# Attention and a mixture of experts in one kernel: the combining of heads moved into the FFN block, loads moved ahead, loops written out, the shared expert split 4 and 4

## The chip, the cores and the metric

The kernel runs on one core of one Trainium2 chip. The metric is the device time of one execution. Before the change its median over 3 runs is 3548.7 us (3544.81 to 3550.03).

## The reference

The input x is 2 x 2048 tokens of 256 numbers. Four blocks follow, each added to x: causal attention, an FFN, full attention with an extra term in its scores, and the same FFN again with the same weights.

```python
x = x + attn_a(layernorm(x))      # 16 heads of 16, causal, softmax, output product, biases
x = x + ffn(layernorm(x))
x = x + attn_b(layernorm(x))      # scores = q.k + q_stp.cross(k3, v3), q_stp = q Wqs', k3 = k Wks', v3 = v Wvs'
x = x + ffn(layernorm(x))

def ffn(flat):                    # 4096 tokens
    probs = softmax(flat @ router_w + router_b)             # 8 experts
    weights = probs of the 2 largest, 0 for the others
    shared_out = gelu(flat @ sw1 + sb1) @ sw2 + sb2         # 256 -> 512 -> 256
    expert_out[e] = gelu(flat @ rw1[e] + rb1[e]) @ rw2[e] + rb2[e]
    return shared_out + sum_e weights[e] * expert_out[e]
```

## The kernel before

Layer A is the causal attention and the first FFN, layer B the other attention and the same FFN code. Tokens are held as 32 tiles of 128 (`NT`), or 8 groups of 512 (`NG`, with `GT` = 4 tiles). A group's additions to X go in two pairs of tiles. A layer goes through four functions, each one block in which every engine has its own written list of instructions; between blocks all engines meet. Inside a block the order on each engine is the order of the code, and semaphores order the engines against each other. SP issues nearly all DMAs, in the order of its code.

**`project`** (L348) normalises each group, turns it (transposes it on TensorE), and computes q, k and v. q and k, and in layer B the extra rows, are written as three bf16 pieces of decreasing size to buffers `PC` (`NPC`, L352: 4 in A, 6 in B) and stored to DRAM; V stays in SBUF. The helper `groups` (L386) runs six of the eight groups in a loop of three iterations on every engine and writes the last two out.

**`units`** (L660) goes through the 32 pairs of batch and head, written out. For a unit SP loads its pieces of q and k into `QS` and `KS`, three buffers each (`SETS`), whose extra rows VectorE sets to one (L1012). TensorE makes scores twice, once to find each row's maximum (VectorE, L1032), once transposed for the exponential (ScalarE, L996), which is multiplied by V and a column of ones (L936). The head's output and its sums go to DRAM (`heads`). At the start SP (L816) and ScalarE (L980) load units 0 and 1. The reciprocals of the sums of batch 0 are made at units 17 and 18 (`FIRST_SUMS` is 17) and stored as `shares`.

**`combine`** (L1087) is a block of its own. For each group SP loads half the heads and half the shares at a time, four loads, into one of three buffers (`NB`). GpSimd and VectorE multiply one half each by its shares (L1132, `scale`), TensorE multiplies by the output weights (L1148), VectorE adds the result to X and takes each tile's statistics (L1174). The sums of batch 1 are loaded, inverted (L1162) and stored as shares after two groups have been issued. At its end come the 32 aggregates of the statistics.

**`experts`** (L1181) begins with the root of all variances on ScalarE, their reciprocal and 32 normalisations on VectorE into `XN`. TensorE turns each group (L1375), ScalarE copies it to `xT`, SP stores the normalised tokens to DRAM (L1337), and the router's product follows groups 3 and 7 (L1383). Then the router runs on VectorE from L1598 on: biases, exponential, the two best experts, a prefix product (`prefix`, L1423) that gives each token a slot, and from it, in four chunks, marks (`mark`) and products (`list_slots`, L1430) that turn slots into lists of tokens. `index` (L1689) makes the indices for the gathers, `choose` the two weights of every token and each tile's expert. Beside the router TensorE works through the shared expert: `shared_up` (L1401), a Gelu on ScalarE into `hTs` (L1544), `shared_down` (L1413), and `add_pair` on VectorE. `HALVES` (L1185) says which groups go ahead of the expert loop (0 to 4) and which after it (5 to 7). The two PSUM buffers `YP` hold a pair each, so `shared_down` waits for the addition two pairs back. TensorE's order between the router and the loop is written at L1473 to L1494.

The expert loop has 71 tiles of 128 slots. `tile_loop` (L1280) gives each engine 16 iterations of four tiles and writes out the last seven; VectorE takes its first four ahead of the loop. A tile is: gather (GpSimd), two transposes (L1440), copy, up-projection (L1450), copy, four transposes (L1459), four Gelus (L1557), down-projection (L1469), addition of the bias, store of its rows to `y_rows`.

Behind the loop each token fetches its two rows back, and VectorE joins them to X (`join`, `combine_tile`, L1742 and L1745), while TensorE does the shared expert's last groups; `add_pair` for these stands between the joins at places given by a list. Layer A then takes statistics and 32 aggregates (L1805) for the next normalisation; layer B stores the tokens.

## Time and profile before

| | us |
| --- | --- |
| median of 3 runs | 3548.7 |
| profiled execution | 3547.71 |
| its span | 3545.70 |
| TensorE busy | 3323.4 (94% of the span) |
| VectorE busy | 2676.9 (75%) |
| ScalarE busy | 2086.7 (59%) |
| GpSimd busy | 482.2 (14%) |
| mean granted clock of TensorE | 0.969 of full speed |

The stages lie in the span so: setup to 54.8; layer A: `project` to 161.9, `units` to 978, `combine` and normalising to 1059.6, router to 1134.9, expert loop to 1441.2, tail to 1496.8; layer B: `project` to 1648.9, `units` to 3032.7, `combine` and normalising to 3115, router to 3190, expert loop to 3496.3, tail to 3545.7.

The rows further down come from one profiled execution. PE is TensorE's products and PEld its loading of weights, DVE is VectorE, ACT is ScalarE, POOL is GpSimd and SPq is SyncE's queue of DMA issues; L1450 is a line of the kernel. PEclk is the granted clock of TensorE, 1.00 for full speed. DMA is the mean busy share of the core's 16 DMA engines. A row of a table by stretches has the stretch, its length, the busy time and number of instructions of PE, PEld, DVE, ACT and POOL, then PEclk, DMA share and GB/s. A row in order of time has start, busy time, engine, line, operation, out<-in and the number merged into it.

### The profile page before, as it was taken

Reading aid. Unit: us, or ns where it says so; the run is one execution under the profiler, and the core shown is the slowest. Engines: PE = TensorE matmul, PEld = TensorE weight load, DVE = VectorE, ACT = ScalarE, POOL = GpSimd, SP = SyncE. Lnnn points to the kernel's source line nnn. Section 1 sums busy time; section 2 is a strip of 40 time slices with the busy share of each in tenths; the row PEclk is TensorE's granted clock in tenths of the full one; section 3 lists DMA queues with packets and bytes.
Section 4 is the critical chain, followed back from the end, with each engine's and each line's share of the span. In section 5 each row is a group of like instructions: output and inputs, shape, how many; then the busy total and the mean of one; then the engine's idle time right before and its main releaser. Section 6 shows DMA issues by size and latency. Waiting matters only on the chain. (4 is left out here: it accounts for less than half of the span.)

```text
span 3545.7 us, 114915 instructions
## 1 busy us (share of the span) xinstructions
PE 3323.4 (94%) x47180; PEld 2439.3 (69%) x47181; DVE 2676.9 (75%) x5431; ACT 2086.7 (59%) x2835; POOL 482.2 (14%) x805
## 2 busy tenths in 40 slices
PE   4799999999969999797999999999999999599998
PEld 3467777777646666442788888887888888466665
DVE  4699999999755222676999999999999999462224
ACT  2557777777712333174777777777777778223332
POOL 1000000000011654000000000000000000105541
PEclk7989999999989999897999999999999999899999
DMA  5711111111240112364001100001101100311115
GB/s 167 250 59 57 48 60 57 48 57 49 66 159 13 63 62 62 119 208 151 28 30 36 36 30 30 30 30 31 32 30 34 37 30 9 110 57 56 63 62 166
DMA packets 194859, 241.20 MB, mean 68 GB/s; under 512 B 31976, under 2 KB 160104, under 8 KB 194152
## 3 DMA queue, kind: packets, MB, share of 16 engines
q1 hardware_dynamic: 172548, 195.82, 17.2%
q0 software_dynamic: 13632, 37.24, 3.3%
q8 instruction: 352, 5.77, 0.7%
q10 hardware_dynamic: 8228, 1.56, 0.2%
q14 instruction: 99, 0.81, 0.1%
HBM read 128.36 MB, written 105.64 MB: 66 GB/s over the span
## 5 line engine op out<-in xcount | busy, mean ns | idle before, releaser
L1032 DVE TENSOR_REDUCE mxB<-MB 128x1 f32<-128x512 f32 x2048 | 1327.2, 689 | 9.3 <-PE MB L877 8.4
L996 ACT ACTIVATE PRB<-SB 128x1024 f32<-128x1024 f32 x1024 | 1046.8, 1026 | 310.9 <-PE SB L877 309.6
L877 PE MATMUL MB<-KSB,QSB 114*32 114x512 bf16 x8192 | 968.4, 387 | 22.4 <-DMA KSB<-kx_pieces 21.4
L877 PE MATMUL SB<-QSB,KSB 116*32 116x512 bf16 x8192 | 710.4, 380 | 0.0
L936 PE MATMUL OB<-PRB,VhB 128*32 128x256 f32 x8192 | 705.9, 380 | 0.9 <-ACT OsbB L988 0.7
L996 ACT ACTIVATE PRA<-SA 128x1024 f32<-128x1024 f32 (+1 forms) x576 | 562.4, 978 | 232.4 <-PE SA L877 230.0
L1032 DVE TENSOR_REDUCE mxA<-MA 128x1 f32<-128x512 f32 x768 | 504.5, 686 | 60.5 <-PE MA L877 46.9
L877 PE MATMUL MA<-KSA,QSA 96*32 96x512 bf16 (+3 forms) x5120 | 479.3, 356 | 29.9 <-DMA KSA<-k_pieces 19.1
L877 PEld LDWEIGHTS MB<-KSB,QSB 114*32 114x32 bf16 x8192 | 367.4, 95 | 133.1 <-DVE mxB L1032 38.8
L936 PEld LDWEIGHTS OB<-PRB,VhB 128*32 128x32 f32 x8192 | 396.0, 111 | 72.4 <-issue 13.5
L877 PEld LDWEIGHTS SB<-QSB,KSB 116*32 116x32 bf16 x8192 | 370.2, 98 | 75.4 <-ACT PRB L996 6.9
L877 PE MATMUL SA<-QSA,KSA 98*32 98x512 bf16 (+3 forms) x5120 | 375.5, 348 | 0.0
L936 PE MATMUL OA<-PRA,VhA 128*32 128x256 f32 (+1 forms) x5376 | 356.3, 339 | 1.4 <-ACT OsbA L988 1.4
L877 PEld LDWEIGHTS MA<-KSA,QSA 96*32 96x32 bf16 x5120 | 181.8, 96 | 121.0 <-DVE mxA L1032 40.0
L936 PEld LDWEIGHTS OA<-PRA,VhA 128*32 128x32 f32 x5376 | 209.1, 110 | 47.2 <-ACT PRA L996 2.4
L1029 DVE CUSTOM_DVE_ANT_0 maskedA<-MA,laterA 128x128 f32<-128x128 f32 (+3 forms) x512 | 240.2, 483 | 1.7
L877 PEld LDWEIGHTS SA<-QSA,KSA 98*32 98x32 bf16 x5120 | 172.4, 97 | 43.7 <-ACT PRA L996 2.5
L1557 ACT ACTIVATE XN_allB<-eTB,b 128x128 f32<-128x128 f32 x284 | 81.0, 368 | 202.1 <-PE eTB L1459 202.1
L1557 ACT ACTIVATE XN_allA<-eTA,b 128x128 f32<-128x128 f32 x284 | 80.9, 368 | 202.1 <-PE eTA L1459 202.1
L783 POOL CAST nmpB<-nmB 128x8 bf16<-128x8 f32 x64 | 12.1, 190 | 1293.4 <-DVE nmB L1040 1293.4
L1751 DVE COPY XN_allA<-eUPA 128x512 f32<-128x512 f32 x71 | 49.1, 691 | 133.3 <-PE eUPA L1450 133.3
L1751 DVE COPY XN_allB<-eUPB 128x512 f32<-128x512 f32 x71 | 49.1, 691 | 133.1 <-PE eUPB L1450 133.1
(329 smaller groups left out, 3800.3 us busy)
## 6 DMA issues: line engine op xcount, KB each, us to landing
QSA<-q_pieces SPq DMA_DIRECT2D x32, 384.0 KB
QSB<-q_pieces SPq DMA_DIRECT2D x32, 384.0 KB
KSA<-k_pieces SPq DMA_DIRECT2D x31, 384.0 KB
KSB<-k_pieces SPq DMA_DIRECT2D x31, 384.0 KB
XN_allA<-y_rows SPq DMA_DIRECT2D x32, 256.0 KB, 2.9
XN_allB<-y_rows SPq DMA_DIRECT2D x32, 256.0 KB, 3.9
q_pieces<-PCA SPq DMA_DIRECT2D x16, 384.0 KB, 3.0
k_pieces<-PCA SPq DMA_DIRECT2D x16, 384.0 KB, 3.2
```

The costliest lines, as they stand in the source:

```text
L783: nc.gpsimd.tensor_copy(nmp[pos][:, 0, :], nm[pos][:, :]).then_inc(s["nm_link"], 1)
L877: last = nc.tensor.matmul(out[32 * j:32 * j + 32, :], weights[:, 32 * j:32 * j + 32], moving, start=start, stop=stop)
L936: last = nc.tensor.matmul(out, Vh[um][:, kt, :], moving, start=kt == 0, stop=kt == last_kt[hf, j])
L996: nc.scalar.activation(PR[(u * NS + x) % NP][:, lo:], SP_[x % 2][:, lo:], ACT.Exp)\
L1029: last = nc.vector.tensor_tensor_reduce(masked[e % 2][:, 0:w], scores_in, later[:, G - w:], 1.0, LOWEST, ALU.add, ALU.max, out)
L1032: last = nc.vector.tensor_reduce(out, scores_in, AX.X, ALU.max)
L1557: last = nc.scalar.activation(hT[k % 2][:, m, :], HP[k % 2][:, m * P:(m + 1) * P], ACT.Gelu, bias=big["b1"][:, bass.ds(e, 1), m:m + 1].rea ...
L1751: nc.vector.tensor_copy(hs[k % 2], UP[k % 2][:, :]).then_inc(s["hs_ready"], 1)
```

## The change

- `attention` and `combine` are gone. A new function `layer` holds V, the first unit's two buffers and the semaphores through the whole layer, and calls `project`, `units` and `experts`.
- In `project` the loops are written out, `NPC` is 5 in both layers, VectorE sets the ones of the first unit's K buffer at its start, and after group 6 SP waits for the stores of batch 0 and loads unit 0. ScalarE's load at the start of `units` and one of VectorE's three settings to one there are gone.
- GpSimd multiplies its half of groups 0 and 1 ahead of its number tables, the others behind them.
- In `units`, at unit 20 (`FIRST_SUMS + 3`), SP loads the heads and shares of groups 0 and 1 into space of V that is no longer used.
- `experts` begins with the combining. It has four buffers of heads: two in V, two in the last half of `XN` for groups 2 and 3, and groups 4 to 7 use the first two again. SP issues the loads of heads for groups 2 and 3, ScalarE their shares. Statistics, aggregates, root, reciprocal and normalising go group by group, and the normalising moves from VectorE to ScalarE, with a factor and an offset (`nmr`, minus mean times reciprocal). SP stores the tokens of group g - 4 behind the loads of group g.
- TensorE's order up to the router is new: the combining product of group g, then the turning of group g - 2; the router's product for groups 0 to 3 ahead of the turning of group 6, two of the shared expert's products of group 0 ahead of the turning of group 7; all four of group 1 ahead of `prefix`.
- The shared expert is split 4 and 4, `index` stands ahead of `choose`, and the places of `add_pair` among the joins are new. In layer A 24 of the 32 aggregates come ahead of the last addition but one. The second half of `xT` and both `hTs` lie in V.
- The expert loop is written out on every engine.

```diff
+        loaded = [sem(f"qk_loaded{tag}{i}") for i in range(SETS)]
+        heads_in = [sem(f"heads_in{tag}{i}") for i in range(max(HEAD_BUFFER) + 1)]
+        with ExitStack() as pairs_st:
+            first = [sb(f"{n}S{tag}0", [P, S], BF16, pairs_st) for n in "QK"]
+            project(nc, tag, causal, big, scratch, V, first, loaded[0], wo_in, sb, pb, sem)
+            units(nc, tag, causal, big, scratch, V, first, loaded, shares_out, o_out, heads_in, sb, pb, sem, side_loads)
+        experts(nc, tag, big, scratch, out, V, wo_in, shares_out, o_out, heads_in, sb, pb, sem, ffn_loaded)
+def load_unit(eng, scratch, u, pair, done, extra):
+    b, h = u // H, u % H
+    for side, buf in zip("qk", pair):
+        eng.dma_start(buf[0:PIECE_ROWS, :], scratch[side][b, :, h * HD:(h + 1) * HD, :]).then_inc(done, 16)
+        if extra:
+            eng.dma_start(buf[PIECE_ROWS:PIECE_ROWS + 6 * C3, :], scratch[side + "x"][b, :, h * C3:(h + 1) * C3, :])\
+                .then_inc(done, 16)
...
+HEAD_BUFFER = (0, 1, 2, 3, 0, 1, 0, 1)
+HEAD_USE = (0, 0, 0, 0, 1, 1, 2, 2)
+HEAD_WORDS = 2 * KD * G
...
+def load_heads(eng, scratch, tag, g, words, done, what="as"):
+    heads, shares = scratch["heads" + tag], scratch["shares" + tag]
+    both = head_buffer(words)
+    b, t0 = g // (NG // B), (g % (NG // B)) * G
+    for kk in range(KD):
+        u = b * H + kk * (H // KD)
+        if "a" in what:
+            eng.dma_start(both[:, 0, kk, :], heads[u:u + H // KD, 0:HD, t0:t0 + G]).then_inc(done, 16)
+        if "s" in what:
+            eng.dma_start(both[:, 1, kk, :], shares[u:u + H // KD, t0:t0 + G].unsqueeze(1)
+                          .to_broadcast([H // KD, HD, G])).then_inc(done, 16)
...
-    NPC = NI
+    NPC = 5
...
-        def groups(eng):
-            with eng.Fori(0, NG // 2 - 1) as i:
-                for par in range(2):
-                    yield i, par, 2 * i + par, True
-            for par in range(2):
-                yield NG // 2 - 1, par, NG - 2 + par, par == 0
+        def groups():
+            for g in range(NG):
+                yield g % 2, g, g + 1 < NG
         @block.vector
         def _(dve):
+            nc.vector.memset(first_pair[1][PIECE_ROWS:, :], 1.0).then_inc(ones_made, 1)
...
+                if g == NG - 2:
+                    for n in range(NPC):
+                        sp.wait_ge(stored[n], STORED * (len(range(n, NI * NG // B, NPC)) + 1))
+                    sp.wait_ge(ones_made, 1)
+                    load_unit(sp, scratch, 0, first_pair, first_loaded, extra)
...
+                if u == FIRST_SUMS + 3:
+                    sp.wait_ge(s["vh_ready"], U // B + 1)
+                    sp.wait_ge(shares_out, 16)
+                    for g in range(2):
+                        load_heads(sp, scratch, tag, g, V[:, g * HEAD_WORDS:(g + 1) * HEAD_WORDS], heads_in[HEAD_BUFFER[g]])
...
     again = out is None
-    HALVES = (range(0, 5), range(5, NG))
+    HALVES = (range(0, 4), range(4, NG))
...
-        xT = sb(f"xT_all{tag}", [P, KD, T], F32, st)
-        hTs = [sb(f"hTs{tag}{i}", [P, HT, G], F32, st) for i in range(2)]
+        xT = [sb(f"xT_all{tag}", [P, T], F32, st), V[:, T:2 * T]]
+        hTs = [V[:, i * HT * G:(i + 1) * HT * G].rearrange("p (m t) -> p m t", t=G) for i in range(2)]
...
+        head_words = [V[:, 0:HEAD_WORDS], V[:, HEAD_WORDS:2 * HEAD_WORDS], flat[:, 3 * HEAD_WORDS:], flat[:, 2 * HEAD_WORDS:3 * HEAD_WORDS]]
+        sums = run[0][:, :, :].rearrange("p t e -> p (t e)")
...
-        def tile_loop(eng, emit, ahead=0):
-            for i in range(ahead * TURN):
-                emit(i, i % TURN)
-            with eng.Fori(ahead, ST // TURN - 1) as j:
-                for k in range(TURN):
-                    emit(TURN * j + k, k)
-            for i in range(ST // TURN * TURN - TURN, ST):
+        def heads_wait(eng, g):
+            eng.wait_ge(heads_in[HEAD_BUFFER[g]], 16 * 2 * KD * (HEAD_USE[g] + 1))
+        def scale(eng, nc_eng, g, kk, done):
+            heads_wait(eng, g)
+            both = head_buffer(head_words[HEAD_BUFFER[g]])
+            nc_eng.tensor_tensor(both[:, 0, kk, :], both[:, 0, kk, :], both[:, 1, kk, :], ALU.mult).then_inc(done, 1)
+        def tile_loop(emit):
+            for i in range(ST):
                 emit(i, i % TURN)
...
+            sp.dma_start(sums, sums_of(heads, 1)).then_inc(s["sums_in"], 16)
+            for g in (2, 3):
+                load_heads(sp, scratch, tag, g, head_words[HEAD_BUFFER[g]], heads_in[HEAD_BUFFER[g]], "a")
+            sp.wait_ge(s["shares_made"], 1)
+            sp.dma_start(sums_of(shares, 1), sums).then_inc(shares_out, 16)
+            sp.wait_ge(shares_out, 32)
             xn_view = scratch["xn"].rearrange("(t p) d -> p t d", p=P)
-            for g in range(NG):
+            def put_normalised(g):
                 sp.wait_ge(s["xn_ready"], GT * (g + 1))
                 sp.dma_start(xn_view[:, g * GT:(g + 1) * GT, :], XN[:, g * GT:(g + 1) * GT, :]).then_inc(s["xn_stored"], 16)
+            for g in range(4, NG):
+                last_use = max(n for n in range(g) if HEAD_BUFFER[n] == HEAD_BUFFER[g])
+                sp.wait_ge(s["out_ready"], 2 * (last_use + 1))
+                load_heads(sp, scratch, tag, g, head_words[HEAD_BUFFER[g]], heads_in[HEAD_BUFFER[g]])
+                put_normalised(g - 4)
+            for g in range(4, NG):
+                put_normalised(g)
             sp.wait_ge(s["xn_stored"], 16 * NG)
...
+            pe.wait_ge(wo_in, 16)
+            def combined_heads(g):
+                pe.wait_ge(s["scaled_pool"], g + 1)
+                pe.wait_ge(s["scaled_dve"], g + 1)
+                both = head_buffer(head_words[HEAD_BUFFER[g]])
+                for pair in range(PAIRS):
+                    n = PAIRS * g + pair
+                    if n >= 2:
+                        pe.wait_ge(s["out_read"], n - 1)
+                    for t in (2 * pair, 2 * pair + 1):
+                        for kk in range(KD):
+                            last = nc.tensor.matmul(UP[n % 2][:, t % 2 * D:(t % 2 + 1) * D],
+                                                    both[:, 0, kk, t * P:(t + 1) * P], big["WO"][:, kk, :],
+                                                    start=kk == 0, stop=kk == KD - 1)
+                    last.then_inc(s["out_ready"], 1)
+            def turn(g):
...
-            shared_up(1, every[0:3])
+            for g in range(NG):
+                combined_heads(g)
+                if g >= 2:
+                    turn(g - 2)
+            logits(0)
+            turn(NG - 2)
+            pe.wait_ge(s["out_read"], PAIRS * NG)
+            shared_up(0, every[0:2])
+            turn(NG - 1)
+            logits(1)
+            turn_logits(0)
+            turn_logits(1)
+            shared_up(0, every[2:])
+            shared_up(1, every)
             prefix()
...
             shared_down(0)
             shared_up(2, every)
             list_slots(0)
@@ -1484,9 +1484,7 @@
             list_slots(2)
             shared_down(2)
             list_slots(3)
-            shared_up(4, every)
             shared_down(3)
-            shared_down(4)
...
         def _(act):
-            nc.scalar.activation(big["std"][:, :], big["mv"][:, :, 1], ACT.Sqrt, bias=big["eps"][:, :])\
-                .then_inc(s["root_done"], 1)
             act.sem_inc(s["xT_ready"], 2 * KD)
             act.sem_inc(s["xgT_ready"], 2)
             act.sem_inc(s["hT_ready"], 2)
-            for g in range(NG):
+            act.wait_ge(shares_out, 16)
+            for g in (2, 3):
+                load_heads(act, scratch, tag, g, head_words[HEAD_BUFFER[g]], heads_in[HEAD_BUFFER[g]], "s")
+            def root(g):
+                act.wait_ge(s["mv_ready"], g + 1)
+                nc.scalar.activation(big["std"][:, g * GT:(g + 1) * GT], big["mv"][:, g * GT:(g + 1) * GT, 1], ACT.Sqrt,
+                                     bias=big["eps"][:, :]).then_inc(s["std_done"], 1)
+            def normalise(g):
+                act.wait_ge(s["nmr_ready"], g + 1)
+                for t in range(g * GT, (g + 1) * GT):
+                    nc.scalar.activation(XN[:, t, :], X[:, t * D:(t + 1) * D], ACT.Identity, bias=big["nmr"][:, t:t + 1],
+                                         scale=big["rstd"][:, t:t + 1]).then_inc(s["xn_ready"], 1)
...
+            for g in range(NG):
+                if g >= 2:
+                    copy_turned(g - 2)
+                root(g)
+                if g == NG - 1:
+                    copy_rows(0)
+                normalise(g)
+            copy_turned(NG - 2)
+            copy_turned(NG - 1)
+            copy_rows(1)
             act.wait_ge(s["ls_ready"], 1)
             nc.scalar.activation(pr[:, :, :], lg[:, :, :], ACT.Exp).then_inc(s["e_done"], 1)
...
+            for g in range(2):
+                scale(dve, nc.vector, g, 1, s["scaled_dve"])
+            dve.wait_ge(s["sums_in"], 16)
+            nc.vector.reciprocal(sums, sums).then_inc(s["shares_made"], 1)
+            for g in range(NG):
+                for n in range(PAIRS * g, PAIRS * (g + 1)):
+                    dve.wait_ge(s["out_ready"], n + 1)
+                    xs = X[:, 2 * n * D:2 * (n + 1) * D]
+                    nc.vector.tensor_tensor(xs, UP[n % 2][:, :], xs, ALU.add).then_inc(s["out_read"], 1)
+                dve.wait_ge(s["out_read"], PAIRS * (g + 1))
+                tiles = slice(g * GT, (g + 1) * GT)
+                for t in range(g * GT, (g + 1) * GT):
+                    nc.vector.bn_stats(big["stats"][:, t, :], X[:, t * D:(t + 1) * D]).then_inc(s["c_measured"], 1)
+                dve.wait_ge(s["c_measured"], GT * (g + 1))
+                for t in range(g * GT, (g + 1) * GT):
+                    last = nc.vector.bn_aggr(big["mv"][:, t, :], big["stats"][:, t, :])
+                last.then_inc(s["mv_ready"], 1)
+                if g + 2 < NG:
+                    scale(dve, nc.vector, g + 2, 1, s["scaled_dve"])
+                dve.wait_ge(s["std_done"], g + 1)
+                nc.vector.reciprocal(big["rstd"][:, tiles], big["std"][:, tiles]).then_inc(s["rstd_done"], 1)
+                dve.wait_ge(s["rstd_done"], g + 1)
+                nc.vector.scalar_tensor_tensor(big["nmr"][:, tiles], big["mv"][:, tiles, 0], -1.0, big["rstd"][:, tiles],
+                                               ALU.mult, ALU.mult).then_inc(s["nmr_ready"], 1)
             dve.wait_ge(s["numbers"], 5)
             nc.vector.tensor_copy(ramp_b[:, :], ramp[:, :]).then_inc(s["preset"], 1)
             nc.vector.tensor_copy(code_b[:, :, :], code[:, :, :]).then_inc(s["preset"], 1)
@@ -1728,8 +1769,8 @@
             add_pair(2)
             add_pair(3)
             mark(3)
+            index()
             choose()
-            index()
...
-            for k, upto in zip(pairs, (5, 6, 10, 11, 12, 14)):
+            for k, upto in zip(pairs, (3, 4, 8, 9, 12, 13, 14, 15)):
                 for n in range(joined, upto):
                     join(n)
                 joined = upto
+                if again and k == NG * PAIRS - 2:
+                    aggregate(0, EARLY_TILES)
                 add_pair(k)
             dve.wait_ge(s["sh_added"], NG * PAIRS)
```

## Rows read from the trace of the kernel before

**Rows 1.** Table by stretches of layer A, from the end of the units to the loop.

```profile
978.40:991.10 12.70, 0.00 (x0) 0.01 (x1) 0.69 (x1) 0.00 (x0) 1.76 (x1) 0.53 0.45 139
991.10:1038.00 46.90, 35.14 (x128) 27.80 (x128) 27.52 (x56) 0.00 (x0) 11.91 (x7) 0.87 0.41 148
1038.00:1059.60 21.60, 14.47 (x104) 10.56 (x105) 13.52 (x69) 11.69 (x21) 0.75 (x5) 0.84 0.61 201
1059.60:1134.90 75.30, 73.78 (x308) 49.37 (x307) 50.23 (x110) 16.09 (x23) 4.03 (x4) 1.00 0.06 20
```

**Rows 2.** Instructions in order of time, TensorE, up-projections (start, us, instruction).

```profile
1259.36 1.98 PE L1450 MATMUL eUPA<-w,XN_allA 128*128 x4 [0.17 <-issue]
...
1276.32 1.98 PE L1450 MATMUL eUPA<-w,XN_allA 128*128 x4 [0.18 <-issue]
...
1407.72 1.88 PE L1450 MATMUL eUPA<-w,XN_allA 128*128 x4
...
1424.13 1.88 PE L1450 MATMUL eUPA<-w,XN_allA 128*128 x4
```

**Rows 3.** In order of time, VectorE at the start of the units.

```profile
164.56 1.76 DVE L1012 MEMSET KSA<- 32x2048 bf16 x1 [0.38 <-issue]
...
174.78 1.29 DVE L1032 TENSOR_REDUCE mxA<-MA 128x1 f32<-128x512 f32 x2 [5.37 <-PE MA L877]
...
1663.21 19.22 DVE L1032 TENSOR_REDUCE mxB<-MB 128x1 f32<-128x512 f32 x32 [7.76 <-PE MB L877]
```

**Rows 4.** In order of time, combining in layer A; in brackets idle time and its releaser.

```profile
994.80 1.75 DVE L1162 RECIPROCAL sumsA<-sumsA 128x256 f32<-128x256 f32 x1 [4.89 <-DMA sumsA<-headsA]
...
1009.03 5.41 PE L1148 MATMUL cOA<-WOA,aTA 128*128 128x256 f32 x16 [3.60 <-POOL aTA L1132]
...
1014.47 0.57 SPq L1113 DMA_DIRECT2D aTA<-headsA  x1
...
1019.93 3.72 PE L1148 MATMUL cOA<-WOA,aTA 128*128 128x256 f32 x16 [1.43 <-POOL aTA L1132]
...
1025.26 1.77 POOL L1132 TENSOR_TENSOR aTA<-aTA,shareA 128x512 f32<-128x512 f32 x1 [5.38 <-DMA shareA<-sharesA]
...
1030.24 1.78 POOL L1132 TENSOR_TENSOR aTA<-aTA,shareA 128x512 f32<-128x512 f32 x1 [3.21 <-DMA shareA<-sharesA]
```

**Rows 5.** In order of time, from the last statistics to the router, layer A.

```profile
1036.61 1.40 DVE L1174 BATCH_NORM_STATS2 stats<-X 128x6 f32<-128x256 f32 x4
...
1043.98 9.46 SPq L1337 DMA_DIRECT2D xn<-XN_allA  x8
...
1059.99 0.49 DVE L1598 TENSOR_TENSOR XN_allA<-eTA,rb 128x128 f32<-128x128 f32 x2 [6.76 <-PE eTA L1391]
```

**Rows 6.** Table by stretches, 2 us inside the product that starts at 1009.03.

```profile
1011.00:1013.00 2.00, 2.00 (x6) 1.62 (x5) 0.10 (x1) 0.00 (x0) 0.05 (x1) 0.50 0.52 183
```

**Rows 7.** In order of time, shared expert and router of layer A.

```profile
1063.89 8.85 PE L1401 MATMUL eUPA<-xT_allA,w 128*128 128x512 f32 x20 [0.69 <-ACT hTsA L1544]
...
1072.58 0.27 PE L1423 MATMUL eTA<-fchosenA,before 128*128 128x256 bf16 x1
...
1113.38 0.23 DVE L1689 TENSOR_SCALAR fsecondA<-eTA 128x71 f32<-128x71 f32 x1 [3.93 <-PE eTA L1430]
...
1134.90 0.63 PE L1440 MATMUL eTA<-identF,XN_allA 128*128 128x128 f32 x4 [0.83 <-issue]
```

**Rows 8.** In order of time, behind the expert loops of layers A and B.

```profile
1441.16 10.46 PE L1401 MATMUL eUPA<-xT_allA,w 128*128 128x512 f32 x24
...
1448.01 0.48 DVE L1742 SCALAR_TENSOR_TENSOR X<-XN_allA,wA,X 128x256 f32<-128x256 f32 x1 [6.11 <-DMA XN_allA<-y_rows]
...
1451.46 7.07 PE L1413 MATMUL eYPA<-w,hTsA 128*128 128x256 f32 x32
...
1492.62 2.22 DVE L1805 BATCH_NORM_AGGREGATE mv<-stats 128x2 f32<-128x6 f32 x32
...
3538.98 0.48 DVE L1745 SCALAR_TENSOR_TENSOR X<-XN_allB,wB,X 128x256 f32<-128x256 f32 x1
```

253 lines of the change are left out of this document (80 added, 173 removed).

## The prediction

> **What bounds the kernel now.** The profiled execution took 3547.71 us around a span of 3545.70, so 2.0 us lie outside the span, and it is 1.0 us under the median of 3548.7. I read the busy shares first, then the table by stages, then the order of time at the joints between the stages. The stretches in which attention runs (194.0 to 975.6 us, 1690.0 to 3029.9 us) are most of the span and their loops were written out already, so only the joints, the two front parts and the expert loops matter. Layer A's table is [rows 1]: from 978.4 us TensorE idles, then it has 35.1 us of work in 46.9 while heads are combined, 14.5 in 21.6 while tokens are normalised and turned, and 73.8 in 75.3 once the router runs. The first two of these stretches are bound by transfers and dependencies, the third by TensorE. Layer B repeats the pattern 2054 to 2055 us later, with 0.8 us more in its front.
>
> **Part 1, loops written out.** In the expert loop the first up-projection of an iteration of four tiles starts at 1259.36 and of the next at 1276.32, 16.96 us. Four tiles of the written-out end run from 1407.72 to 1424.13, 16.41 us [rows 2]. The difference of 0.55 us is TensorE's own, at the jump back. There are 16 iterations a layer: 16 x 0.55 = 8.8 us, for both layers **-17.5 us**. Ends: 0 (if straight code loses it elsewhere) and -20. The projection's loops cost nothing to begin with: groups follow each other at the same distance in the loop and in its written-out end, as TensorE works from one into the next. Five piece buffers instead of 4 (A) or 6 (B) I cost at nothing: a buffer of B comes round after 5 of the 6 pieces of a group, some 14 us, against about 8 us from filling to landing; if that cover went, a wait of at most 3 us a group.
>
> **Part 2, first unit's operands loaded ahead.** In A the first reduction of the units is at 174.78, after VectorE idled 5.37 us for TensorE, which itself waited for the K load; in B it is at 1663.21, after 7.76 us idle. Ahead of that VectorE sets three buffers to one, each 1.76 + 0.38 = 2.14 us, and one of the three moves into the projection, where VectorE waits anyway [rows 3]. With unit 0 in place VectorE is late next, and the prologue that follows is a run of reductions on it: A gains 5.4 + 2.1 = 7.5, B 7.8 + 2.1, less the half microsecond until scores exist, 9.5. Sum **-17 us**. SP issues the two (B: four) loads between the last two groups' stores. Each issue costs SP about 0.6 us, as a load in [rows 4] does, and SP has 2 to 3 us free there; the 0.8 MB may hold back the last stores by up to 2.5 us. Ends -12 and -20.
>
> **Part 3, the front.** Let T be 978.4, the start of the block after the units. Before, the router's first step on VectorE is at 1059.99, T+81.6 [rows 5]. What the new front is made of:
> - Transfers. One group's four loads are 1 MB. Group 6 was issued at 1014.47 and used from 1025.26, 10.8 us, with group 5 ahead of it until 1018.1, so 7.2 us alone; group 7 followed 5.0 us behind [rows 4]. I take 5.2 us each when queued. A store of normalised tokens is 0.5 MB; eight are issued in 9.5 us [rows 5].
> - Engines. GpSimd's product 1.77 us, TensorE's 16 matmuls 3.7 us [rows 4] and 8 transposes 1.0. VectorE per group: two additions 1.3, four statistics 1.4 [rows 5], the rest (aggregate, product, reciprocal, waits for ScalarE) about 2.2, together 4.9. ScalarE: root, four scalings, two copies, about 3.2.
>
> Groups 0 and 1 are there at T, so TensorE starts at T+2.2 instead of T+12.7. VectorE is held until the sums of batch 1 are in: their reciprocal started at 994.80, T+16.4, behind three groups of loads [rows 4]; now only four ScalarE-issued share loads are beside it, and I take T+6.6 (ends T+5, T+12). Then the shares go out, and SP waits for them: group 4 is issued at T+12.6 and lands at T+19.8, group 5 at T+26.5 (a store of tokens between). Groups 6 and 7 reuse the buffers of 4 and 5: each waits for landing, 1.8 us of GpSimd and 3.7 us of TensorE. Group 6 is issued at T+26 and lands at T+33.2, group 7 at T+32.3 and lands at T+39.9. VectorE stands in its own queue for these, since its product for group g+2 is ahead of the scale factors of group g. Behind group 7: GpSimd 1.8, matmuls 3.7 (ends T+45.4), addition, statistics, root and factors 4.2, scaling 1.6, then transposes behind two shared-expert products (3.4 us of TensorE placed ahead of them, 1.7 of it felt), copies, router product and turning 6.3: T+59.2, that is 22.4 us earlier. Gaps of 3 to 5 us on TensorE remain. After one of 3.60 us, ahead of 1009.03, 16 matmuls took 5.41 instead of 3.72 us [rows 4], and the granted clock inside them was 0.50, the level of 1.2 GHz [rows 6]. I charge 2 us for that: **-20 us in A, -21 in B**. Ends per layer: -6, if each of the four late groups keeps its whole 10.8 us in series (T+75); -27, if TensorE and VectorE alone set 5 us a group (T+54).
>
> On the transfers: groups 2 and 3 are now issued half by SP and half by ScalarE. In the combine stretch the share of the 16 engines is 0.41 to 0.45 at 139 to 148 GB/s [rows 1]. The Trainium skill ("DMA: Bandwidth & Descriptors", Rules for kernel authors) says that the size of the outermost dimension caps how many engines a transfer uses, and these loads have 8 units outermost; by that rule two issuers do not speed them up, the share near one half agrees, and with two issuers at double rate the sum would be about 5 us better per layer.
>
> **Part 4, the half that is shared.** Four groups of the shared expert stand ahead of the loop instead of five. The removed group is 16 products x 0.43 + 32 x 0.22 = 13.9 us of TensorE [rows 8], but not all of it is won ahead of the loop. The two products placed in the front don't start ScalarE's Gelu earlier, since the exponential is ahead of it in its queue: the third product waits for a Gelu at 1063.89 before [rows 7] and still stands 3.9 us behind the router's first step. All four products of group 1 now precede the prefix product (1.7 us later than 1072.58), and the chain of marks moves by that. The last index list is then ready at 1114.8 instead of 1113.38; index takes 1.6 us, then choose 2.9 us, which ran earlier, ahead of a wait of 3.93 us [rows 7]. Only then come additions 4 and 5, and the down-projection of group 3 needs addition 4 for its buffer: it starts at 1120.1 instead of 1114.8, and TensorE idles 5.3 us, a new wait. It ends at 1127.1, and the loop's first transposes are at 1127.9 instead of 1134.90: -7.0. Two idle stretches of 4 and 5 us there should cost the clock 1.7 us each by [rows 4, 6]: **-3.6 per layer, -7 both**. Ends -14 each (no new wait) and +1.
>
> **Part 5, the tails.** Count from E, the end of the last expert product (1441.16 and 3496.25). A: VectorE began joining at E+6.9 and had its aggregates from 1492.62 to 1494.84, E+53.7; it was the bound, 1.24 us a tile. TensorE's products run until E+10.3 and then down- and up-projections of 7 us each alternate [rows 8]. With four groups the pairs come at E+13.8, 17.3, 27.6, 31.1, 41.5, 45.0, 48.4 and 51.9. Walking the new order with 2.48 us a join and 0.7 an addition ends the last join at E+56.4, and statistics and 8 aggregates at E+57.7: **+4.0**. B: joins are 1.84 us; the last ended at 3539.46, E+43.2 [rows 8], and the stores drained at E+49.4, back to back. Now the last addition waits for TensorE (E+51.9), the join ends at E+54.4, and one lone store takes some 3.6 us: E+58.0, **+8.6**. Ends +2 to +6 and +7 to +11.
>
> Loads of heads during the units: eight DMAs at 0.6 us on SP in unit 20, after the middle output. The next row of maxima is due half a unit later, over 12 us in A; I take 0, and at worst +5 us in A.
>
> **Sum.** -17.5 - 17 - 41 - 7 + 12.6 = -69.9, so 3547.7 - 69.9 = 3477.8, and 1 us more for the median: **3479 us**.
>
> **Rivals.**
> 1. Loads set the pace of the front (the lower end of part 3): 14 us less gain per layer, 3479 + 28 = 3507 us. For it: GpSimd waited for loads in all eight groups. Against: late loads overlap in pairs.
> 2. No clock loss and quicker sums: part 3 at -25, part 4 at -7 each layer: 3479 - 9 - 7 = 3463; with the upper ends 3450.
> 3. Slower than before: written-out expert tiles starve for instructions. 142 tiles x 0.65 us = 92 us would give 3479 + 17 + 92 = 3588 us; it decides from a loss of 0.5 us a tile beyond the loop's own (70/142). Against it: the written-out tiles ran at 4.10 us each [rows 2], and attention, written out already, ran with denser instructions. The Trainium skill ("Runtime: NRT & Kernel Launch", Instruction fetch mechanics) has fetching run ahead in sequence and broken by taken jumps; by that rule this rival is out, and the 0.55 us at the jump agrees.
> 4. The halving doesn't pay at all, the tails giving back more than is won: it is in the forecast in part (+12.6 against -7), so undoing part 4 would make the changed kernel some 5 us faster.
>
> **How the numbers follow.** Forecast 0.58 (its own range 3464 to 3494), rival 1 0.17, rival 2 0.2, rival 3 or another cause of a slower kernel 0.03, no change 0.02. The range 3450 to 3508 holds the forecast and both near rivals. A measurement of this kernel tells 0.2% (7 us) from no change. Faster 0.95, same 0.02, slower 0.03.
>
> **What would show it.** Iterations gone: 4.10 us between up-projections everywhere. First reductions 7 to 10 us behind the block's start minus two memsets. The router's first step at T+61. TensorE idle some 5 us ahead of the down-projection of group 3, ended by VectorE's addition. B's stores ending 8 us later from E. The prediction is wrong if the router's first step is later than T+72, if an expert tile takes over 4.3 us, or if attention's stretches change by over 3 us.

## The result and the profile after

The changed kernel takes 3511.07 us, median of 4 runs (3508.46 to 3513.73), against 3548.64 before; the ratio is 0.9896 with the interval 0.9879 to 0.9913. That is 37.6 us less, where 69 were forecast, and 3 us above the upper end of the range.

The profiled execution took 3508.46 us around a span of 3506.70, 39.0 less than before. The page of the changed kernel (busy time, share, instructions) shows TensorE as busy as before, 3323.8 us against 3323.4, so what went was its idle time:

```profile
span 3506.7 us, 112776 instructions
...
PE 3323.8 (95%) x47180; PEld 2425.9 (69%) x47180; DVE 2674.6 (76%) x5396; ACT 2123.2 (61%) x2912; POOL 481.1 (14%) x805
```

Laid over each other at the same instructions, the two traces share these 39 us out as follows (A and B are the layers; minus is time won; T is the start of the block behind the units, 979.7 in A and 3009.3 in B):

| stretch, ended by | A | forecast | B | forecast |
| --- | --- | --- | --- | --- |
| projection, first reduction | -6.7 | -7.5 | -5.7 | -9.5 |
| units, last copy of an output | **+7.9** | 0 | -1.2 | 0 |
| front, router's first step | **-10.5** | -20 | **-11.2** | -21 |
| router, first up-projection | -1.7 | -3.6 | -3.4 | -3.6 |
| loop, last expert product | -9.0 | -8.8 | -9.2 | -8.8 |
| tail, next block's first turning or the end | +3.4 | +4.0 | +8.3 | +8.6 |

Two places hold 27 of the 31 us that are missing: the front of both layers (19) and one unit of layer A (8). B's projection and A's router hold most of the rest.

**The front.** In the table by stretches of the changed kernel (columns as in [rows 1]) the whole front is one row; below it are the router's stretch, 5.4 us near its head, and 2 us in which the loads of group 4 have just been issued.

```profile
979.60:1050.70 71.10, 53.10 (x240) 40.05 (x240) 40.01 (x109) 30.05 (x60) 13.75 (x13) 0.84 0.48 167
1050.70:1124.00 73.30, 62.53 (x250) 41.96 (x251) 48.78 (x108) 12.94 (x19) 4.26 (x4) 0.91 0.02 8
1054.60:1060.00 5.40, 5.40 (x7) 2.30 (x8) 5.02 (x23) 1.19 (x2) 0.00 (x0) 0.50 0.01 3
996.00:998.00 2.00, 2.00 (x6) 1.61 (x5) 1.93 (x11) 0.49 (x2) 0.83 (x1) 0.50 0.21 37
```

In order of time, the changed kernel's late groups and what TensorE does behind the load of group 6:

```profile
987.51 0.34 SPq L1290 DMA_DIRECT2D sharesA<-frunA  x1
...
995.87 0.59 SPq L376 DMA_DIRECT2D VA<-headsA  x1
...
1006.60 1.77 POOL L1228 TENSOR_TENSOR VA<-VA 128x512 f32<-128x512 f32 x1 [9.77 <-DMA VA<-sharesA]
...
1014.54 0.59 SPq L376 DMA_DIRECT2D VA<-headsA  x1
...
1024.76 0.69 DVE L1228 TENSOR_TENSOR VA<-VA 128x512 f32<-128x512 f32 x1 [6.79 <-DMA VA<-sharesA]
...
1024.80 1.77 POOL L1228 TENSOR_TENSOR VA<-VA 128x512 f32<-128x512 f32 x1 [9.91 <-DMA VA<-sharesA]
...
1027.33 6.72 PE L1349 MATMUL eUPA<-WOA,VA 128*128 128x256 f32 x16 [7.11 <-DVE X L1609]
...
1031.39 1.77 POOL L1228 TENSOR_TENSOR VA<-VA 128x512 f32<-128x512 f32 x1 [4.82 <-DMA VA<-sharesA]
...
1050.66 0.49 DVE L1639 TENSOR_TENSOR XN_allA<-eTA,rb 128x128 f32<-128x128 f32 x2 [8.71 <-PE eTA L1379]
```

The reader is to see four things. The shares' store goes out at T+7.8 (T+8.4 was implied), but SP, which waits for its landing, issues group 4 only at T+16.2, 8.4 us later. Group 4 then takes 10.7 us from issue to use, group 6 10.3; these are the 10.8 of [rows 4] again, not 7.2. TensorE idles 7.11 us; the row names VectorE's addition as what ended the wait, but that addition stood in VectorE's list behind its product for group 6, which had waited 6.79 us for the load. The 16 products behind the gap take 6.72 us where [rows 4] have 3.72. And the router's first step is at T+71.0, not T+61 (the sum's T+59.2 and 2 us for the clock). The chain of waits of the changed kernel, which passes through layer B, says it in three lines (start, us, what is waited for):

```profile
3017.01 8.37 DMA sharesB<-frunB
3027.25 8.63 DMA VB<-sharesB
...
3051.36 10.45 DMA VB<-sharesB
```

**The unit.** In order of time in layer A, unit 20 and its successor:

```profile
704.43 0.65 SPq L376 DMA_DIRECT2D VA<-headsA  x1
...
708.98 0.20 DVE L1082 COPY nmTA<-MA 16x128 bf16<-16x128 bf16 x1
...
711.60 0.78 SPq L378 DMA_DIRECT2D VA<-sharesA  x1
...
718.37 15.60 SPq L857 DMA_DIRECT2D QSA<-nmTA  x2
...
726.99 0.62 PE L912 MATMUL SA<-QSA,KSA 98*32 98x512 bf16 x4 [5.33 <-DMA QSA<-nmTA]
```

A row of maxima is copied at 708.98 and waits 9.4 us for its issue. SP is in its eight issues until 712.4, then has a unit's two loads and five stores, and issues the row at 718.37; the row is used 8.6 us after that, and TensorE idles 5.33 us for it. Copies of outputs, which stood 6.6 us earlier than before up to 706.9, stand 0.8 to 1.3 us later from 732.0 on.

**The router, the projection and the loop**, in order of time:

```profile
1054.57 2.08 PE L1389 MATMUL eUPA<-xT_allA,w 128*128 128x512 f32 x2 [4.11 <-ACT VA L1567]
...
1108.24 0.23 DVE L1730 TENSOR_SCALAR fsecondA<-eTA 128x71 f32<-128x71 f32 x1 [6.35 <-PE eTA L1418]
...
1113.37 9.83 PE L1401 MATMUL eYPA<-w,VA 128*128 128x256 f32 x32 [5.16 <-DVE X L1762]
...
1268.74 1.88 PE L1438 MATMUL eUPA<-w,XN_allA 128*128 x4
1272.84 1.88 PE L1438 MATMUL eUPA<-w,XN_allA 128*128 x4
...
1625.27 1.39 ACT L538 ACTIVATE V1V2B<-PEB,xb 48x512 f32<-48x512 f32 x2 [6.05 <-DMA q_pieces<-PCB]
...
1640.91 4.28 DVE L1065 TENSOR_REDUCE mxB<-MB 128x1 f32<-128x512 f32 x7
```

The rows are in order: TensorE's third product of the shared expert, VectorE's wait for the last list, the down-projection of group 3, two up-projections of the loop, and B's projection with its first reduction. The wait of 5.16 us ahead of the down-projection is the forecast's 5.3. Its 32 products take 9.83 us instead of the 7.07 of [rows 8]. The wait of 4.11 us ahead of the third product, 0.69 in [rows 7], is the forecast's idle stretch of 4 us; the next 5.4 us run at a granted clock of 0.50, the level of 1.2 GHz. Up-projections stand 4.10 us apart where the jump was. In the last group of B's projection ScalarE waits 6.05 us for a piece buffer, against 1.50 in the same place before.

### The profile page after: what moved, and what is told of

It reads as the page before. It is cut to its first block, busy times and chain, and to the rows that moved or that the text cites. A ratio compares the mean times of both kernels' runs of the same rounds, so it can differ in the third digit from the quotient of the medians.

```text
span 3506.7 us, 112776 instructions
## 1 busy us (share of the span) xinstructions
PE 3323.8 (95%) x47180; PEld 2425.9 (69%) x47180; DVE 2674.6 (76%) x5396; ACT 2123.2 (61%) x2912; POOL 481.1 (14%) x805
## 3 DMA queue, kind: packets, MB, share of 16 engines
q1 hardware_dynamic: 171688, 194.58, 16.8%
## 4 chain that ended last, share of the span: by engine, by line
PE 28%; DVE 23%; DMA 1%; issue 1%; ACT 0%; SPq 0%; DVEq 0%; ACTq 0%
DVE mxB L1065 22%; PE SB L912 6%; PE OB L971 5%; PE MB L912 5%; PE eUPB L1438 3%; PE eYPB L1457 3%; PE eYPB L1401 1%; PE eUPB L1389 1%; PE eTB L1447 1%; DMA VB<-sharesB 1%; PE eTB L1428 0%; PE eUPB L1349 0%; DMA sharesB<-frunB 0%; DVE nmB L1073 0%; DVE nmTB L1082 0%
## 5 line engine op out<-in xcount | busy, mean ns | idle before, releaser
L912 PE MATMUL MB<-KSB,QSB 114*32 114x512 bf16 x8192 | 959.5, 387 | 17.0 <-DVEq L1046 12.6
```

The costliest lines, as they stand in the source:

```text
L912: last = nc.tensor.matmul(out[32 * j:32 * j + 32, :], weights[:, 32 * j:32 * j + 32], moving, start=start, stop=stop)
```

## The experiments

All are edits of the changed kernel. Times of the stretches come from one profile each; where no ratio is given, the total is one run. How far a stretch moves without a cause can be read from the eight kernels whose front is the same (the changed kernel and experiments 1, 2, 3, 7, 8, 9 and 10): their router's first step is at T+69.3 to T+71.0 in A and at T+68.4 to T+71.9 in B. Smaller differences in the front say nothing.

**1. The loads of unit 20, one a unit.**

```diff
-                if u == FIRST_SUMS + 3:
-                    for g in range(2):
-                        load_heads(sp, ..., g, ...)
+                if 0 <= u - (FIRST_SUMS + 3) < 8:
+                    load_heads(sp, ..., one of the eight)
```

> The changed kernel, but the eight loads of heads and shares for groups 0 and 1 are issued one a unit in units 20 to 27 instead of all in unit 20. Theory: in the changed kernel these eight issues (704.43 to 712.4 us on SP) and their 2 MB hold up the next row of maxima in layer A (copied at 708.98, issued at 718.37, used at 726.99), which costs layer A's units 7.9 us; one at a time costs nothing, so the last copy of the units in A comes 7.9 us earlier (968.5 instead of 976.4), layer B's units stay, and the total falls by 8 us. Rival: the traffic of the loads slows the units wherever it falls; then the last copy stays within 2 us of 976.4 and the total within 2 us.

Measured: 3501.86 us, ratio to before 0.9877 (0.9860 to 0.9893). The row of maxima goes out 1.2 us after its copy:

```profile
709.68 0.20 DVE L1084 COPY nmTA<-MA 16x128 bf16<-16x128 bf16 x1
...
710.87 16.10 SPq L857 DMA_DIRECT2D QSA<-nmTA  x2
```

Layer A's units lose nothing against before (-0.1 instead of +7.9); every other stretch stays within 1 us of the changed kernel. So these loads, put together at that place, cost 8 us.

**2. ScalarE issues them.** `load_heads(act, ...)` behind ScalarE's copy of unit 20's first output.

> The changed kernel, but ScalarE issues the eight loads of unit 20, all at once, behind its copy of that unit's first output. It tells SP's issue time from the traffic. If the loss of 7.9 us in layer A's units is SP's time, the row of maxima goes out at about 710 and the loss falls to what ScalarE's own 5 to 8 us of issuing costs, 0 to 3 us. If it is the 2 MB ahead of the 4 KB row in the transfers, 5 us or more of the loss stay. I expect the second in part: 4 us lost in A.

Measured: 3524.81 us; units of A +10.3 against before, of B +10.7. In order of time, in this kernel:

```profile
705.58 1.18 ACTq L376 DMA_DIRECT2D VA<-headsA  x1
...
715.33 1.94 ACT L1023 ACTIVATE PRA<-SA 128x1024 f32<-128x1024 f32 x2 [9.22 <-issue]
```

The expected 4 us were wrong: ScalarE's exponentials stand still for 9.22 us, and both layers' units wait for them. In the changed kernel B lost nothing (-1.2). Since ScalarE's own stop hides all else, this run doesn't tell SP's time from the traffic. By the Trainium skill ("DMA: Bandwidth & Descriptors", Issuing engines are not separate DMA queues) a second issuer saves only the time of issuing. This trace agrees: the eight issues that took SP 8.0 us here stop ScalarE for 9.22, an engine that had no time to spare.

**3. All eight together, behind a row of maxima.** The block that experiment 1 takes out stands, with its `for` loop, behind `put_max(u, um, u, 1)`, which issues a row.

> The changed kernel with the eight loads of unit 20 still issued together, but right behind a row of maxima instead of behind the unit's first output, so that the next row is due some 12 us later and only that output stands between. It tells the order on SP from the traffic. If the 7.9 us lost in layer A's units come from SP's issues ahead of the row (it went out 7.5 us late), they fall to 0 to 2 us. If they come from 2 MB moving ahead of a 4 KB row, 4 us or more stay. I expect the first; layer B as now.

Measured: 3500.48 us, units of A -0.2 against before. In order of time, the last of the eight loads and the next row:

```profile
690.58 0.57 SPq L378 DMA_DIRECT2D VA<-sharesA  x1
...
699.89 0.21 DVE L1081 COPY nmTA<-MA 16x128 bf16<-16x128 bf16 x1
...
700.13 0.70 SPq L857 DMA_DIRECT2D QSA<-nmTA  x1
```

The same 2 MB at once cost nothing when no row is due behind them, so the traffic as such doesn't slow the units; the place does. This run doesn't tell which part of the harm at the bad place is SP's list and which the transfers, as no row follows for 9 us. The traces of the changed kernel and of experiment 1 do in part: the row waited 9.4 us for its issue instead of 1.2, and its last landing came 8.2 us after the issue instead of 5.9. So most of the delay is SP's list, and some 2 us more came on the row's way behind the loads.

**4. Six buffers of heads.**

```diff
-HEAD_BUFFER = (0, 1, 2, 3, 0, 1, 0, 1)
+HEAD_BUFFER = (0, 1, 2, 3, 4, 5, 0, 1)
-            for g in (2, 3):
+            for g in (2, 3, 4, 5):
                 load_heads(sp, ..., "a")
```

> The changed kernel with six buffers of heads instead of four (the two new ones lie in the upper halves of both xT halves, not yet in use), so the heads of groups 4 and 5 are loaded from the block's start, their shares right behind the shares' store, and groups 6 and 7 go into the buffers of groups 0 and 1. Theory (the front is held by each late pair's load starting only when a buffer is free: waits of 3.8 and 6.8 us on VectorE, and TensorE at half clock behind them): the router's first step falls from T+71.0 to about T+59 in A and by as much in B, total 22 to 24 us less. Rival (the front is bound by the amount moved, 6 MB of heads and shares and 4 MB of tokens at about 170 GB/s): first step at T+67 or later, total at most 8 us less.

Measured: 3494.54 us, ratio 0.9855 (0.9839 to 0.9872). First step at T+63.8 in A and T+64.6 in B: 7.1 and 6.4 us less than in the changed kernel, between the two theories. The four additional loads now stand ahead of the shares' store, which goes out at 992.09 (T+11.8), and SP issues the shares of group 4 at 1001.73, 9.6 us later.

**5. The order of SP alone.** Four buffers, but all loads of groups 4 to 7 ahead of every store of tokens.

> The changed kernel with four buffers of heads as it has, but SP issues the loads of groups 4 to 7 ahead of every store of normalised tokens. It splits the front's 15 us between buffers and SP's order. Theory: the stores in between hold group 5's loads by 1.6 us and take up the transfers while groups 5 and 7 land, so the router's first step falls from T+71.0 to about T+67; the rest is the reuse of two buffers. Rival: the order alone carries most of it, T+60 or less. Second rival: nothing, T+70 or later.

Measured: 3506.08 us; first step at T+70.0 in A and T+69.6 in B, inside the range of the kernels with the old order, so the second rival came. Group 4 and group 6, issue and use:

```profile
994.71 0.59 SPq L376 DMA_DIRECT2D VA<-headsA  x1
...
1004.61 1.77 POOL L1228 TENSOR_TENSOR VA<-VA 128x512 f32<-128x512 f32 x1 [8.86 <-DMA VA<-sharesA]
...
1012.55 0.57 SPq L376 DMA_DIRECT2D VA<-headsA  x1
...
1022.96 1.77 POOL L1228 TENSOR_TENSOR VA<-VA 128x512 f32<-128x512 f32 x1 [11.49 <-DMA VA<-sharesA]
```

With four buffers the order shows nothing: group 6 can be issued only once its buffer is free. And with no store of tokens between the loads, a group still takes 9.9 and 10.4 us from issue to use, so the stores aren't what makes a load long.

**6. No late loads at all.** The kernel leaves out the loads of groups 4 to 7 and multiplies what is in the buffers.

> The changed kernel without the loads of heads and shares for groups 4 to 7; GpSimd and VectorE multiply what the buffers hold from earlier groups, so that part of the result is of other data. It gives the floor of the front. Theory (loads hold it): the router's first step falls from T+71.0 to T+52 to T+56 in both layers, total 30 us or more less. Rival (the engines' own chain of 5 to 6.6 us a group, with TensorE at half clock after its gaps, holds it): T+62 or later.

Measured: 3474.23 us, first step at T+54.0 in A:

```profile
1034.72 0.49 DVE L1639 TENSOR_TENSOR XN_allA<-eTA,rb 128x128 f32<-128x128 f32 x2 [8.72 <-PE eTA L1379]
```

That is the floor with this order of the engines: the T+54 that the prediction had as the best end of part 3. The late loads hold the other 17 us.

**7. Additions 4 and 5 ahead of `index`.**

```diff
             mark(3)
+            add_pair(4)
+            add_pair(5)
             index()
             choose()
```

> The changed kernel with the additions of pairs 4 and 5 put ahead of index, where VectorE idles 6.35 us, instead of behind index and choose. Theory: TensorE's wait of 5.16 us ahead of the down-projection of group 3 goes, and with it the half clock inside it (9.83 instead of 7.07 us): the loop's first transposes come 7.9 us earlier in A and 7.5 in B, counted from the router's first step (73.4 us now), total 15 us less. Rival: the gathers, which need index, are late next, because index and choose still end at the same time; then the loop starts only 3 us earlier in each layer, total 6 us less.

Measured: 3491.67 us, ratio 0.9848 (0.9832 to 0.9865). From the router's first step to the first up-projection it is 8.3 us less in A and 7.6 in B. In order of time in this kernel:

```profile
1103.86 0.69 DVE L1762 TENSOR_TENSOR X<-eYPA,X 128x512 f32<-128x512 f32 x1 [1.88 <-PE eYPA L1401]
...
1108.14 7.12 PE L1401 MATMUL eYPA<-w,VA 128*128 128x256 f32 x32
```

The down-projection has no wait in front of it and takes 7.12 us: of the 7.9 us, 5.16 were the wait and 2.7 the half clock. The gathers weren't late. The total fell by 19.4 us and not by 15; the rest lies in stretches that this edit doesn't touch, 2.7 of it in B's front.

**8. The split 5 and 3 again**, with `choose` ahead of `index` and the old places of the additions.

> The changed kernel with the shared expert split 5 and 3 as before, choose ahead of index, the places of the additions as before. Theory (the halving as it stands pays nothing): ahead of the loop one more group is 13.9 us of TensorE, but the wait of 5.16 us and the half clock behind it (2.8 us) go, so the loop starts 6 us later in each layer; the tails give back 3.4 us in A and 8.3 in B; total 0 to 1 us more, no difference. Rival (the halving carries some of the gain): total over 5 us more.

Measured: 3508.57 us, ratio 0.9893 (0.9877 to 0.9910), against 0.9896 of the changed kernel: no difference. From the router's first step the loop starts 4.3 and 7.4 us later, and the tails are 3.9 and 8.2 us shorter, which comes to 0.3 us less in all. Rival 4 of the prediction is right in that part 4, as it stood, paid nothing; its 5 us of loss aren't seen in the stretches, and the totals alone couldn't tell 5 us.

**9. The expert loop as a loop.**

> The changed kernel with the expert loop of the kernel before: 16 iterations of four tiles on every engine, the last seven tiles written out. Theory: 0.55 us of TensorE's time at each jump back, so the stretch from the loop's first up-projection to the last expert product grows from 296.0 to about 305.0 us in each layer and every other stretch stays; total 18 us more. Rival: part of the 9 us came from what stands around the loop (another start, another order of the tokens), then the growth is under 6 us a layer.

Measured: 3530.2 us; the loop takes 8.9 us more in A and 9.6 in B, and every other stretch stays within 2.5 us. So the gain of part 1 is the expert loop's, written out.

**10. Unit 0 loaded at the units' start.**

> The changed kernel with unit 0 loaded as before: at the start of the units, q by SP and k by ScalarE, with VectorE's three settings to one there; the projection keeps its written-out loops and five piece buffers. Theory (the load ahead is worth about 10 us in B, but its transfers hold up the stores of the last group, so that ScalarE waits 4.6 us for its fifth-last buffer there): without it the last group of the projection in B is back at 17 us from the one before it (21.3 now) and the first reduction comes 6 us later in B (by the gaps gone and the stores' wait back) and 5 to 6 us later in A, total 11 to 13 us more. Rival (five buffers instead of six cost the 4.6 us by themselves): the last group stays at 21 us and the first reduction in B comes 10 us later.

Measured: 3516.01 us, 7.6 us more in the span, where 11 to 13 were expected. From the first turning of the projection to the first reduction it is 4.8 us more in B and 3.7 in A; 6 and 5 to 6 were expected. The last group of B's projection, with five buffers still, takes 16.8 us, and ScalarE's wait there is 1.50 again:

```profile
1621.86 1.39 ACT L539 ACTIVATE V1V2B<-PEB,xb 48x512 f32<-48x512 f32 x2 [1.50 <-issue]
```

So five buffers cost nothing by themselves, and the load ahead has a price of 4.5 us in B, about half of the 9.3 that it would bring (4.8 came): four loads stand ahead of the last group's stores, and ScalarE waits for one of the stores behind them.

**11. Three edits joined**: 1, 7 and 4 with SP's order mended, the shares' store ahead of the heads of groups 4 and 5 and all loads ahead of the stores of tokens.

> The changed kernel with three edits: the loads of unit 20 spread over units 20 to 27, the additions of pairs 4 and 5 ahead of index, and six buffers of heads with SP's order mended (shares' store ahead of the heads of groups 4 and 5, all loads ahead of the stores of tokens). Theory: the three gains add, 8 us in layer A's units, 8 ahead of each loop, and the front at T+60 instead of the T+64 of the kernel with six buffers alone, 11 us less than now in each layer; total 3511 - 8 - 16 - 22 = 3465 us. Rival: without the stores in between the loads still take 6 us a group, the front stays at T+64 and the total at 3473 us; and the stores of tokens, now later, hold up the first gathers.

Measured: 3456.14 us, ratio to before 0.9742 (0.9726 to 0.9759), 9 us better than expected. First step at T+55.5 in A, 15.5 us less than in the changed kernel; in B the front is 13.9 us shorter. Against the floor that is 1.5 us more in A and 3.8 in B. In A the buffers alone were worth 7.1 us and the order alone nothing that shows; together they are worth 15.5. In the table by stretches, this kernel's front:

```profile
973.70:1029.20 55.50, 47.53 (x240) 36.34 (x240) 38.34 (x109) 30.08 (x60) 12.12 (x13) 0.94 0.59 213
990.00:1010.00 20.00, 18.92 (x99) 16.52 (x98) 16.80 (x53) 13.04 (x28) 5.12 (x4) 0.94 0.66 250
```

The same bytes move at 213 GB/s instead of 167, and at 250 for 20 us: the changed kernel's front wasn't bound by what the transfers can carry. The three edits add up: 8 us in A's units, 17 ahead of the loops and 29 in the fronts, of the 55 by which the total fell.

**12. Two more edits on top of 11**: unit 0 loaded behind the k pieces of the last group, and the first two Gelus of the shared expert ahead of the exponential.

```diff
+            gelu_shared(0, 0)
             copy_rows(1)
+            gelu_shared(0, 1)
```

> The kernel with the three edits joined, and two more: unit 0 is loaded behind the k pieces of the projection's last group, where SP idles 5 us, instead of ahead of that group's stores; and ScalarE does the first Gelu of the shared expert ahead of its copy of the last logits and the second behind it, both ahead of the exponential. Theory: ScalarE's wait of 6.05 us in B's last group falls back to 1.5, so the first reduction in B comes 4.5 us earlier and in A about 1 us; TensorE's wait of 4.11 us behind the turning of the logits goes except 0.6 us, with 1 us of half clock, so the loop starts 4 to 5 us earlier in each layer; total 3456 - 5.5 - 9 = 3442 us. Rival: unit 0 now lands late and the first reduction waits for it, so that B gains under 1 us; and the two table loads put ahead of the exponential make the router that much later, which returns the 4 us: total within 3 us of 3456.

Measured: 3444.56 us, median of 5 runs, ratio to before 0.9706 (0.9693 to 0.9719). Counted from the router's first step, the loops start 4.65 and 4.8 us earlier than in experiment 11, as expected. That step itself, measured from the units' last output, comes 1.6 us later in A and 1.7 earlier in B; the rival's later router could be in that, but kernels with the same front differ by as much. B's first reduction comes 1.9 us earlier and not 4.5: ScalarE's wait is back at 1.50, but the block now ends later behind VectorE's last work (6.41 us until its first instruction in the units, 3.91 in the changed kernel); the last stores stand behind the loads in SP's list now. This kernel beats both, the kernel before by 104 us and the changed kernel by 66.

## Why the prediction was right or wrong

- **Part 1, loops: right.** -18.2 us for 17.5 forecast, and experiment 9 gives back 18.5; the 0.55 us at the jump was a sound price. By the Trainium skill's rule on taken jumps ("Runtime: NRT & Kernel Launch", Instruction fetch mechanics) straight code shouldn't starve; the trace agrees, with 4.10 us from one up-projection to the next in the rows above. Rival 3 fell; its 0.65 us a tile stands in no row.
- **Part 2, first unit: right in kind, mis-sized in B.** A gave 6.7 us in this trace and 4.3 to 7.4 over the eleven kernels that are the same up to there, for 7.5. B gave 5.7 us, or 6.9 with its units, for 9.5. I had named the cover (14 us until a buffer comes round) and the price if it went (3 us), and then taken zero; the trace has 4.55. The step that failed is "SP has 2 to 3 us free there": the stores behind the four loads free their buffers late, and ScalarE waits for one of the five.
- **Loads of heads in the units: wrong.** "The next row of maxima is due half a unit later, over 12 us in A", says the prediction, and takes 0. Rows in A aren't evenly spaced: copies stand at 699.89, 707.99 and 724.38 in experiment 3, 8.1 and 16.4 us apart, and 12 is only their mean. The loads began at 704.43, in the short interval, and the next row was copied 4.6 us later. SP still had two loads and five stores to issue ahead of it; the row waited 9.4 us, 8.2 longer than with the loads spread. Experiments 1 and 3 show that it is the place in SP's list that counts. The worst case of 5 us was too small too.
- **Part 3, the front: wrong in size, right in mechanism.** It was near rival 1, whose T+75 had each of four groups in series with 10.8 us; T+71.0 came. Two terms failed. First, a load was given 7.2 us, on the ground that 3.6 of the 10.8 were a queue ahead; 10.7 and 10.3 came. Group 4 had nothing ahead of it: the loads before it were in use at 995.56, and from 996 to 998 only 37 GB/s moved. The row had the right number, and the correction was wrong. What comes in behind such a load shares the transfers with it, but experiment 5 shows that the stores of tokens aren't the reason; what one group takes with nothing around it no run shows, so that cause stays open. Second, SP's wait for the shares' store was taken as 4.2 us (T+8.4 to T+12.6); it is 8.4, behind 2 MB of loads. 3.5 and 3.1 us on groups 4 and 6 and 3.6 on the issue of group 4 make the 10. The clock term held on this path: group 4's products take 1.7 us more than 3.7, where 2 were charged. In all, products of 5.73, 5.38, 5.38 and 6.72 us have 8 us too much, but most of that lies beside waits for loads. Behind the landing of group 7 (T+51.7) the rest took the 19.3 us of the sum.
- **"Against: late loads overlap in pairs" fell.** They do overlap (group 5 comes 6.5 us behind 4), but the second pair can't start until the first pair's buffers are free. Experiments 4, 5 and 11 show that only more buffers and the order together undo it in full.
- **Part 4: right in both waits, mis-sized in their price.** The idle stretches of 4 and 5 us were there (4.11 and 5.16). Each was charged 1.7 us of clock. Behind the first, `prefix` stands 17.4 us after the router's first step (12.6 in [rows 5, 7], 14.3 by the forecast before its clock term), so that one cost 3.1; the second cost 2.7 (9.83 us against the 7.12 of experiment 7). Together that is 2.4 us more than charged, about the 1.9 by which A missed; B gained 3.4 of 3.6. The new wait of 5 us was foreseen and left in, though moving two additions removes it. Rival 4 came true as far as it says that nothing was won.
- **Part 5, tails: right**, +11.7 for +12.6.
- **The signs named beforehand.** The first step came 1 us short of the T+72 that was to show the prediction wrong, and no tile took 4.3 us. But the third sign was met: A's attention changed by 7.9 us, where 3 was the limit.
- **The chances.** Rival 1 had 0.17, and its 3507 us lies 4 us from the measured time. That nearness is luck: the fronts lost 19 us and not 28, and 8 came from a unit that rival 1 doesn't speak of. The range's upper end was rival 1 alone with every other term as forecast, and left no room for two terms failing together.

## What to carry to other kernels

A load given to a queue costs what stands behind it in that queue, until the next thing that somebody waits for: ask of every insertion which small, urgent transfer is next in the list, and put the large ones right behind it and not right ahead of it. A chain of loads that reuse buffers is priced by the whole time from issue to use in the trace before, with nothing taken off for a queue; and the number of buffers and the order of issues are tried together, since either alone may show little or nothing. An engine's addition, copy or Gelu that frees a buffer belongs ahead of longer work, where that work isn't waited for as early, even if it is small: moving two additions of 0.7 us was worth 16 us here.

## What the runs showed of the hardware

- The gaps of 3 to 7 us on TensorE in this front cost more than themselves: behind those of 3.0, 3.7, 5.3 and 7.1 us, 16 products took 5.4 to 6.7 us instead of 3.7, and the granted clock was 0.50 in 996 to 998 and in 1054.6 to 1060. Without its gap of 5.16 us the down-projection of 32 products fell from 9.83 to 7.12 us.
- Eight DMA issues in a row stopped ScalarE for 9.22 us and took SP 8.0 in the changed kernel and 6.0 in experiment 3; most single ones take 0.57 to 0.65. In each of these rows one or more of the later ones took 1.3 to 2.1 us.
- A store of 128 KB behind 2 MB of loads took 8.4 us to be reported, and a group's loads of 1 MB took 10.3 to 10.8 us from issue to use, while 173 to 182 GB/s moved; with more loads queued the same engines moved 250 GB/s at a share of 0.66. The share near one half, which the prediction took as a sign of a cap, is thus no ceiling of this stretch. By the rule of the Trainium skill ("DMA: Bandwidth & Descriptors", Rules for kernel authors) each of these loads is confined to 8 of the 16 engines by its outermost dimension; no run here changed that dimension. Stores of tokens lie in those 20 us too, so what one such load alone can reach stays open.
- The start of layer A moved by up to 3.2 us between kernels that are the same up to there (first reduction at 167.3 to 170.5 us), so a gain in A's projection can't be read from one trace to better than that.
